# Order of TensorE's contractions at the row boundaries of a graph convolution on an 8192 x 8192 matrix

## The edit

Within a row a unit below the diagonal is contracted in the list as soon as it is read, where before the newest one stayed in `waiting` until the next arrived, the last of a row until behind the degrees. Behind the degrees of rows up to 5 the units of the diagonal stand before the held ones, where they stood behind them. The sums of rows 0 and 2 are saved at piece 8 of rows 2 and 4, where it was piece 4.

```diff
@@ plan_readings
                 order.waiting.append(u)
                 order.waiting += carried
                 carried = []
+                while order.waiting:
+                    order.contract()
             elif J == K:
                 diagonal.append(u)
-            while len(order.waiting) > 1:
-                order.contract()
         first.append(row)
         order.degrees(K, weights)
         if K < blocks - 2:
 
-            order.waiting += held_before + diagonal
+            order.waiting += diagonal + held_before
             while order.waiting:
                 order.contract()
         else:
@@ saves
             at = {}
             if K - 2 in HELD:
-                at.setdefault(4, []).append(K - 2)
+                at.setdefault(8, []).append(K - 2)
             if K >= 1 and K - 1 not in HELD:
                 at.setdefault(18 if K == 1 or K - 2 in HELD else 10, []).append(K - 1)
             return at.get(done, [])
```

## The computation

```python
def _L0_gnn_ref(x, adj, W):
    A_hat = adj + jnp.eye(adj.shape[0], dtype=adj.dtype)
    d_inv_sqrt = jnp.sum(A_hat, axis=1) ** (-0.5)
    A_norm = d_inv_sqrt[:, None] * A_hat * d_inv_sqrt[None, :]
    support = x @ W.T
    out = A_norm @ support
    return jax.nn.relu(out)
...
x = x + _L0_gnn_ref(_layernorm(x, axis=-1), adj, L0_gnn_W)      # x (8192, 128), adj (8192, 8192), float32
x = x + _L0_ffn_ref(_layernorm(x, axis=-1)[None], ...)[0]       # slice attention with a small state-space mixer
```

## The kernel as it stood

| | |
|---|---|
| time, median of 3 runs | 1652.01 us (1651.75 to 1652.7) |
| profiled execution | 1651.39 us, span 1649.7 us |
| TensorE matmuls busy | 1208.7 us (73%) |
| VectorE busy | 1125.1 us (68%) |
| ScalarE busy | 708.5 us (43%) |
| GpSimd busy | 916.4 us (56%) |
| DMA | 430.26 MB, mean 261 GB/s |

### One profiled run, no edit

One profiled execution on the slowest core, in us unless ns is written; L12 is line 12 of the kernel. 1 busy time (PEld: TensorE's weight loads), 2 busy tenths in 40 slices (PEclk: granted clock), 3 DMA queues, 4 the chain that ended last, 5 costly groups with the idle time before them and its releaser, 6 DMA issues. The chain is left out here.

```text
span 1649.7 us, 13616 instructions
## 1 busy us (share of the span) xinstructions
PE 1208.7 (73%) x3106; PEld 570.6 (35%) x3106; DVE 1125.1 (68%) x1364; ACT 708.5 (43%) x3025; POOL 916.4 (56%) x1210
## 2 busy tenths in 40 slices
PE   2115218627559749759859959899999999996698
PEld 1003113213224224334324424444444444442454
DVE  5453565776765867869858965787777777765644
ACT  3443443443535544545553530345444545445111
POOL 2121143433524646647747855699999989964002
PEclk9998559759869869979969979999999999998589
DMA  8996997999987989989977996798988888958554
GB/s 299 387 337 237 348 296 222 347 291 283 336 267 236 309 257 300 308 253 286 293 211 223 292 265 184 228 273 272 271 267 270 266 256 271 277 158 176 102 134 147
DMA packets 241840, 430.26 MB, mean 261 GB/s; under 512 B 88136, under 2 KB 138440, under 8 KB 241760
## 3 DMA queue, kind: packets, MB, share of 16 engines
q0 software_dynamic: 148992, 273.76, 57.1%
q1 hardware_dynamic: 92768, 155.64, 28.8%
HBM read 407.30 MB, written 20.97 MB: 260 GB/s over the span
## 5 line engine op out<-in xcount | busy, mean ns | idle before, releaser
L1479 POOL DMA_DIRECT2D raw<-in_adj x1024 | 729.0, 719 | 564.9 <-DVE turned L1045 234.8
L678 PE MATMUL acc<-turned,store 128*128 128x512 f32 x1984 | 903.3, 612 | 66.9 <-DVE turned L1045 60.3
L1045 DVE STREAM_TRANSPOSE turned<-raw 128x2048 f32<-128x2048 f32 x248 | 567.1, 2295 | 196.2 <-PE acc L678 196.2
L678 PEld LDWEIGHTS acc<-turned,store 128*128 128x128 f32 x1984 | 388.0, 197 | 561.5 <-issue 518.2
L907 ACT ACTIVATE x_in<-raw 128x256 f32<-128x256 f32 x608 | 245.0, 404 | 336.3 <-DMA raw<-in_adj 245.5
L1064 DVE TENSOR_REDUCE part_c<-raw 128x3 f32<-128x768 f32 x152 | 142.9, 940 | 94.6 <-DMA raw<-in_adj 93.4
L973 ACT ACTIVATE turned<-turned,neg_mx 128x64 f32<-128x64 f32 x512 | 170.4, 338 | 23.4 <-POOL turned L1522 23.3
L716 PE MATMUL bank_d<-mid,row_st 128*128 128x4 f32 x32 | 7.9, 352 | 216.4 <-DVE nat L1118 216.4
L1060 DVE TENSOR_REDUCE part_n<-raw 128x1 f32<-128x1024 f32 x104 | 122.8, 1204 | 56.2 <-DMA raw<-in_adj 56.1
L903 ACT ACTIVATE x_in<-raw 128x1024 f32<-128x1024 f32 x104 | 109.8, 1056 | 89.1 <-DMA raw<-in_adj 84.4
L907 ACT ACTIVATION_READ_ACCUMULATOR x_in<-raw 128x1 f32 x608 | 113.4, 187 | 0.0
(11 more groups left out here) (215 smaller groups left out, 873.4 us busy)
## 6 DMA issues: line engine op xcount, KB each, us to landing
raw<-in_adj POOLq DMA_DIRECT2D x1024, 256.0 KB, 6.5
raw<-in_adj SPq DMA_DIRECT2D x104, 1024.0 KB, 9.8
sw_dram<-turned SPq DMA_DIRECT2D x64, 256.0 KB, 4.1
raw<-sw_dram SPq DMA_DIRECT2D x64, 256.0 KB, 6.9
store<-in_x SPq DMA_DIRECT2D x32, 128.0 KB, 10.6
x_in<-in_x SPq DMA_DIRECT2D x16, 256.0 KB, 5.0
out_x<-turned POOLq DMA_DIRECT2D x16, 256.0 KB, 3.3
store<-in_L_ffn_hy_in_w SPq DMA_DIRECT2D x9, 256.0 KB, 12.6
```

The source lines that it names most:

```text
L678: ins = pe.matmul(acc[b][:, :], support(u.J)[:, w, :], columns(u)[:, w, :], start=(u.first and w == 0), stop=(u.last and w == NW - 1), ski ...
L1045: dve.transpose(columns(u)[:, :, p.r * PR:(p.r + 1) * PR].rearrange("p w (u q) -> p u w q", q=Q), raw[:, p.slot, :].rearrange("p (u w q) - ...
L1479: pool.dma_start(raw[Q * a:Q * (a + 1), p.slot, :], src).then_inc(g_in[p.slot], 16)
```

## A guess before measuring

The prediction took transfers as the first stage's limit, though not always, with TensorE busy 626.6 of 675.0 us in the second stage. Its terms, 11 + 10 + 7 + 3 - 6 = 25 us less, gave 1627 us, between 1613 and 1642.

## Measured

New time over old: 0.9744, so faster.

The changed kernel takes 1608.07 us (median of 4 runs, 1606.23 to 1613.46) beside 1651.88 us before: a ratio of 0.9744, 95% interval 0.9717 to 0.9771. It is faster by 43.8 us, where 25 us were forecast. The profiled execution has a span of 1607.1 us (1649.7 before), so 42.6 us are to be found.

The account below looks back on a forecast made before the run.

Parts of the forecast that it names:

- The start of the second stage: Row 7 to the second stage: the first transpose waits 12.40 us for the moved unit; 11 us taken off.
- Row 7: Row 6 to row 7: the first unit needs no buffer wait (5.55 us); gains about 10 of 16 us of idle transfers.
- Row 4: Row 4: diagonal first frees its buffers earlier, removing most of a 13.28 us wait; 7 us gained, as ScalarE stops later.
- Row 2: Row 2: held transposes wait for row 0's held units, now behind two units more and one less; 6 us lost.
- the term for rows 3, 5 and 6: Rows 3, 5 and 6 of the first stage: 3 us gained together.
- opening statement: First stage, until 974.7 us: transfers are the limit, but not always; busy 0.91 of row 4, 0.88 of row 7.
- strongest way to the other side: Rows 2 and 4: held units, now last, stall ScalarE and the ring by 14 us each, gains vanish behind transfers; 1660 us.

## Review

### Why the prediction was right in direction and too small

The main cause: the last unit below the diagonal of each row is now contracted ahead of the row's degrees, in time in which TensorE had stood idle. Its buffer is therefore free when the next row's first unit wants it. With this at-once contraction alone the kernel took 1605.54 us (ratio 0.9736, 0.9713 to 0.976), the whole change 1608.07 us (0.9744, 0.9717 to 0.9771). Without it, with the diagonal's units put before the held ones and the sums moved, the kernel took 1656.57 us beside 1651.06 us, 0.38% more.

25 us were forecast and 43.8 us came (42.6 us in the profiled executions). Right, by the two traces:

- The start of the second stage: 11 us were forecast from a 12.40 us wait of the first transpose for the moved unit; the time behind row 7's degrees fell by 11.1 us.
- Row 7: 10 us were forecast from the share in which its transfers idled and a 5.55 us gap on TensorE, which was taken for the buffer wait of the row's first unit. That wait itself was 11.86 us and is gone; the row fell by 11.5 us, all waits of its transposes for TensorE from 26.1 us to 14.4 us. The 16 units between the two degrees run in one stretch now.
- Row 4: 7 us were forecast from a 13.28 us wait for the diagonal's buffer, with something kept back for ScalarE's later stop; it fell by 8.7 us. The size is in part luck: the 13.28 us wait fell to 0.70 us, but a wait of 7.57 us for the buffer of the row's first unit took its place, and the at-once contraction took away another of 4.74 us that was not in the forecast. With the at-once contraction alone the row fell by 2.5 us.
- Row 2: 6 us of loss were forecast, because the held transposes wait for held units that now come last; it grew by 6.1 us, the wait from 11.84 us to 21.79 us.

The step that failed is the term for rows 3, 5 and 6, put at 3 us together. They gave 6.3 + 7.3 + 5.5 = 19.1 us, and this is nearly all of what was missed (16.1 of 42.6 - 25 = 17.6 us). The prediction names no row of the trace for that term; the only thing in it that speaks for so little is its opening statement that the transfers are the limit where they do not idle, and theirs were busy 0.95, 0.96 and 0.98 of the row. But in each of these rows the first transpose waited 6.17, 6.92 and 6.77 us for the row before's last unit, the same wait that the prediction did count at the start of the second stage, and it came back in full: with the at-once contraction in rows 2, 4 and 5 alone, whose last units hold those buffers, rows 3, 5 and 6 shortened by 6.8, 7.3 and 6.6 us and the kernel took 1632.34 us beside 1651.06 us. The transfers then moved 325, 304 and 292 GB/s, where they had moved 305, 285 and 275 GB/s at a share that looked full.

The Trainium skill, page Perfetto Trace Analysis, section Identifying the Most-Contended Engine, judges DMA by HBM utilization (the memory bandwidth in use) instead of occupancy, which it calls misleading with 16 DMA engines. The runs here agree: a share of 0.96 stood at 285 GB/s, and the same row reached 304 GB/s. The same page of the Trainium skill, section Optimization Strategy, says that a gap that repeats, on the engine that should be saturated, can mean too few buffers. Here one wait for a buffer, of 6 to 7 us, stood at the start of each of three rows, though on VectorE, which was no full engine there (93 of 120 us busy in row 5); the cure was an earlier release, and no run added a buffer.

Put at nothing: row 1, which grew by 1.8 us. The first unit of row 1 now stands ahead of the last two weight transposes in TensorE's list, and ScalarE's wait for those transposes grew from 17.9 us to 25.7 us. The growth comes with the at-once contraction (the row took 118.8 us with it alone and 116.8 us with the rest of the change alone); that the weight transposes are its cause is not shown.

The prediction's strongest way to the other side was that held units, contracted last, stall ScalarE and the ring, for 1660 us. (Its figures do not add up to that: 14 us in each of two rows on 1652 us are 1680 us, if no gain is left.) The stall is real and was only moved out of reach: the whole change but with the sums saved at piece 4 again had ScalarE stand 28.58 us in row 4, the transfers fell to 1 GB/s for 12 us, and the kernel took 1629.36 us. So the move of the sums pays for the held units coming last; whether it would gain anything with the held units first was not run.

What stays open: whether diagonal first is worth anything beside the at-once contraction. With the sums moved it cost row 2 10.3 us and gave row 4 6.2 us, and the totals, 1605.54 and 1608.07 us, have overlapping intervals. Also open is whether a fourth buffer would give what the earlier release gave.

### To carry to other kernels

When an in-order engine idles ahead of a barrier (here 14 to 64 us ahead of each of rows 1 to 7's degrees), look for work that is ready and does not need the barrier, and ask who waits for its buffer: the gain is about that waiter's idle time, once for every row, so read that wait in every row and not only in those whose transfers look idle. Transfers can deliver more than a share near 1 suggests. When a release is put later, follow every engine that waits for it, and give the one that blocks a shared ring a later place as well; when one wait goes, look for the next behind it (here 7.57 us in row 4).

### What the runs showed of the hardware that was not expected

The DMA share is no scale that ends at 1, and a value just below 1 is no ceiling: with the at-once contraction in rows 2, 4 and 5 alone, rows 3, 5 and 6 went from 0.95, 0.96 and 0.98 (305, 285 and 275 GB/s) to 1.01, 1.02 and 1.05 (325, 304 and 292 GB/s), with the same pieces and the same order of loads, once one wait of 6 to 7 us was gone from each.
